# A recurrent feature-interaction tower on one core: the first two groups schedule layer 1 and the row fetches later, VectorE clears a tile in place of GpSimd, and two dense outputs move beside the last G

### Which function is being tuned?

```python
# B = 1024 samples, M = 40 fields, D = 16, three layers of H = 128
e = jnp.stack([tbl_f[ids[:, f]] for f in range(40)], axis=1)      # 40 gathered rows per sample
x = e
for k in (k0, k1, k2):                                             # k1, k2: (128, 128, 40)
    x = jnp.einsum('bhd,bmd,ohm->bod', x, e, k)
    outputs.append(jnp.sum(x, axis=-1))
h = jnp.concatenate([z, dense_ctx], axis=1)                        # (1024, 400)
h = jnp.maximum(h @ W_top1 + b_top1, 0.0)                          # 512
h = jnp.maximum(h @ W_top2 + b_top2, 0.0)                          # 256
y = h @ W_top3
```

### What does the change do?

In tile 0, groups 0 and 1 (`LATE_GROUPS`) place the next group's products, blocks, `x_high`, `x_low` and `sum_z1` at later steps; product 0, which was made a group ahead, moves into the list. GpSimd issues no gather in the first chunk and 11, 14, 14, 16 entries of index copies and gathers in the four groups of tile 0, where it was 22, 11, 11, 11. The clearing of `eBlk` and its mask column go from GpSimd to VectorE, and the clearing of `wide` on VectorE goes behind the first group's layer 1. In the last tile, dense outputs 26 and 27 leave the stream of banks: TensorE makes 26 ahead of the last `make_G` and 27 behind it, and the PSUM banks of the last outputs are assigned anew.

```diff
+LATE_GROUPS = 2
+PRODUCT_LATE = [13, 16, 19, 22, 25, 28, 31]
+BLOCK_LATE = [16, 19, 22, 25, 28, 31, 34]
+X_HIGH_LATE, X_LOW_LATE, SUM_Z1_LATE, AHEAD_LATE = 36, 37, 38, 39
+FETCHES = [FIELDS + 1, 14, 14, 16]
...
-DENSE_AT = [5 * n for n in range(DENSE_FIRST)] + [66 + 4 * n for n in range(BESIDE - DENSE_FIRST)]
+LATE = 2
+DENSE_AT = ([5 * n for n in range(DENSE_FIRST)]
+            + [66 + 4 * n for n in range(BESIDE - LATE - DENSE_FIRST)])
...
-            return (pX1, pP, Y[1], Y[3], Y[0], Y[2], Y[4])[n - BESIDE][:, 0:w]
+            return (pX1, Y[1], Y[3], Y[0], Y[2], Y[4], pP)[n - BESIDE][:, 0:w]
...
+        def is_late(T, g):
+            return is_tile(T, 0) and g < LATE_GROUPS
...
-            def group(T, g, ahead):
-                work = []
-                for a in ahead:
-                    work.append(lambda a=a: indices(T, g + a))
-                    for q in range(FIELDS):
-                        work.append(lambda a=a, q=q: gather(
-                            idx[:, (g + a) % 2, q:q + 1], (g + a) % 2, q))
-                spread = np.linspace(0, len(work), CHUNKS * ADDS + 1).astype(int).tolist()
+            def fetch(T, g):
+                return [lambda: indices(T, g)] + [
+                    lambda q=q: gather(idx[:, g % 2, q:q + 1], g % 2, q) for q in range(FIELDS)]
+
+            def group(T, g, work, first):
+                slots = CHUNKS * ADDS - first
+                spread = [0] * first + np.linspace(0, len(work), slots + 1).astype(int).tolist()
...
-                    if is_tile(T, 0) and g == 0:
-                        group(T, g, (2, 3))
+                    if start:
+                        n = sum(FETCHES[:g])
+                        group(T, g, ahead[n:n + FETCHES[g]], ADDS if g == 0 else 0)
                     else:
-                        group(T, g, (3,) if not last or g == 0 else ())
+                        group(T, g, fetch(T, g + 3) if not last or g == 0 else [], 0)
...
-            pool.memset(eBlk[:, :, :, :, :], 0.0).then_inc(blk_clear, 1)
...
-            dve.memset(wide[:, :], 0.0).then_inc(wide_clear, 1)
+            dve.memset(eBlk[:, :, :, :, :], 0.0).then_inc(blk_clear, 1)
...
+                late = is_late(T, g)
                 if nxt:
-                    for j in range(1, BLOCKS):
-                        others.append((PRODUCT_AT[j], lambda j=j: product(T, g + 1, j)))
-                    others.append((X_LOW, lambda: x_low(T, g + 1)))
-                    others.append((SUM_Z1, lambda: sum_z1(T, g + 1)))
-                if nxt2:
-                    others.append((AHEAD_AT, lambda: product(T, g + 2, 0)))
+                    for j in range(0 if late else 1, BLOCKS):
+                        others.append(((PRODUCT_LATE if late else PRODUCT_AT)[j],
+                                       lambda j=j: product(T, g + 1, j)))
+                    others.append((X_LOW_LATE if late else X_LOW, lambda: x_low(T, g + 1)))
+                    others.append((SUM_Z1_LATE if late else SUM_Z1, lambda: sum_z1(T, g + 1)))
+                if nxt2 and not is_late(T, g + 1):
+                    others.append((AHEAD_LATE if late else AHEAD_AT, lambda: product(T, g + 2, 0)))
...
-            product(0, 1, 0)
+            dve.memset(wide[:, :], 0.0).then_inc(wide_clear, 1)
...
-                    others.append((X_HIGH, lambda: x_high(T, g + 1)))
+                    others.append((X_HIGH_LATE if is_late(T, g) else X_HIGH,
+                                   lambda: x_high(T, g + 1)))
...
-            for t in range(TILE_CHUNKS - 2, TILE_CHUNKS):
-                copy_G((TILES - 1) * TILE_CHUNKS + t, TILES - 1, t)
+            copy_G(ALL_CHUNKS - 2, TILES - 1, TILE_CHUNKS - 2)
+            activate(BESIDE - 2)
+            copy_G(ALL_CHUNKS - 1, TILES - 1, TILE_CHUNKS - 1)
+            activate(BESIDE - 1)
...
-                if k == 1:
-                    pe.wait_ge(mlp_act, BESIDE)
-                if k > 1:
-                    pe.wait_ge(stt_done, STTS * (ALL_CHUNKS - 1) + BANK_M * (k - 1))
+                else:
+                    pe.wait_ge(stt_done, STTS * (ALL_CHUNKS - 1) + BANK_M * k)
...
-                    for j, at in enumerate(BLOCK_AT):
+                    for j, at in enumerate(BLOCK_LATE if is_late(T, g) else BLOCK_AT):
...
+            dense_output(BESIDE - 2)
             make_G(K, TILES - 1, TILE_CHUNKS - 1)
+            dense_output(BESIDE - 1)
```

More of the change, by code:

```diff
@@ L360, in tile @@
             def tile(T):
-                last = is_tile(T, TILES - 1)
+                start, last = is_tile(T, 0), is_tile(T, TILES - 1)
+                ahead = [what for g in range(GROUPS + 1) for what in fetch(T, g + 2)] if start else []
                 for g in range(GROUPS):
-                    if is_tile(T, 0) and g == 0:
-                        group(T, g, (2, 3))
+                    if start:
+                        n = sum(FETCHES[:g])
+                        group(T, g, ahead[n:n + FETCHES[g]], ADDS if g == 0 else 0)
                     else:
-                        group(T, g, (3,) if not last or g == 0 else ())
+                        group(T, g, fetch(T, g + 3) if not last or g == 0 else [], 0)
             pool.wait_ge(idx_in, 32)
@@ L391, in _ @@
             dve.tensor_tensor(w0flat, w0flat, w0b, ALU.add).then_inc(w0_ready, 1)
+            dve.wait_ge(blk_clear, 1)
+            dve.wait_ge(consts_in, 32)
+            for half in range(2):
+                dve.tensor_copy(eBlk[:, half, :, :, M],
+                                mask[:, None, :].to_broadcast([128, CHUNKS, CHUNK_B])
+                                ).then_inc(blk_clear, 1)
             dve.wait_ge(k1_high, 1)
```

### What does the profiler show before the change?

How to read it: one execution, slowest core, us unless ns; L and a number is a source line. 1 busy time by engine, 2 the same in 40 slices (tenths; PEclk the granted TensorE clock), 3 DMA queues, 4 the chain that set the end, 5 groups by cost and what they waited for, 6 DMA issues and landing times.

```text
span 1355.7 us, 26009 instructions
## 1 busy us (share of the span) xinstructions
PE 1304.8 (96%) x5556; PEld 979.7 (72%) x5556; DVE 1111.4 (82%) x2979; ACT 813.2 (60%) x2805; POOL 1024.0 (76%) x870
## 2 busy tenths in 40 slices
PE   2779999999999999999999999999999999999998
PEld 1457777777777777777777777777777777777786
DVE  3379999888898888888898888888988888776663
ACT  1356666666666666666666666666666666555562
POOL 7588888888887888878788878887788887643341
PEclk9899999999999999999999999999999999999999
DMA  5532222222222222222222222222222221220000
GB/s 170 196 73 67 70 70 66 53 68 63 44 64 67 69 60 57 67 57 45 65 69 69 50 65 63 54 52 66 69 65 53 67 62 43 61 50 18 3 1 1
DMA packets 136319, 83.73 MB, mean 62 GB/s; under 512 B 94191, under 2 KB 104687, under 8 KB 135936
## 3 DMA queue, kind: packets, MB, share of 16 engines
q1 hardware_dynamic: 125952, 79.89, 21.4%
q0 software_dynamic: 10240, 2.64, 2.4%
HBM read 75.91 MB, written 3.94 MB: 59 GB/s over the span
## 4 chain that ended last, share of the span: by engine, by line
PE 90%; issue 3%; POOL 3%; ACT 1%; DMA 1%; DVE 1%; SPq 0%; ACTq 0%; DVEq 0%; POOLq 0%
PE Y L711 21%; PE Y L712 21%; PE Y L713 21%; PE pX L619 13%; PE pG L631 5%; PE pP L643 5%; POOL rows L321 2%; PE pP L689 1%; ACT scaled L553 1%; PE pG L643 1%; DVE acc L437 1%; POOL acc L354 0%; PE pP L685 0%; PE pP L684 0%; PE pP L683 0%
## 5 line engine op out<-in xcount | busy, mean ns | idle before, releaser
L553 ACT ACTIVATE scaled<-Y,eT 128x128 f32<-128x128 f32 x2560 | 731.6, 371 | 487.9 <-PE Y L713 479.3
L437 DVE SCALAR_TENSOR_TENSOR acc<-Y,eT,acc 128x128 f32<-128x128 f32 x2560 | 713.0, 343 | 172.5 <-PE Y L713 125.4
L711 PE MATMUL Y<-k1H,xH 128*128 128x512 f32 x1280 | 636.1, 497 | 11.1 <-DVE acc L437 9.0
L354 POOL TENSOR_TENSOR acc<-acc,scaled 128x512 f32<-128x512 f32 x384 | 505.9, 1317 | 72.8 <-ACT scaled L553 56.1
L713 PE MATMUL Y<-k1H,xL 128*128 128x512 f32 x1280 | 507.4, 396 | 0.0
L712 PE MATMUL Y<-k1L,xH 128*128 128x512 f32 x1280 | 507.3, 396 | 0.0
L321 POOL DMA_INDIRECT rows<-in_table,idx x300 | 301.7, 1006 | 49.0 <-issue 25.0
L711 PEld LDWEIGHTS Y<-k1H,xH 128*128 128x128 f32 x1280 | 242.5, 189 | 113.2 <-issue 47.9
L350 POOL TENSOR_TENSOR acc<-scaled 128x512 f32<-128x512 f32 x128 | 175.3, 1370 | 175.4 <-ACT scaled L553 173.5
L712 PEld LDWEIGHTS Y<-k1L,xH 128*128 128x128 f32 x1280 | 243.9, 191 | 86.3 <-issue 49.8
L713 PEld LDWEIGHTS Y<-k1H,xL 128*128 128x128 f32 x1280 | 241.3, 189 | 57.1
(11 more groups left out here) (70 smaller groups left out, 287.3 us busy)
## 6 DMA issues: line engine op xcount, KB each, us to landing
prod<-e SPq DMA_DIRECT2D x224, 240.0 KB
eRep<-e SPq DMA_DIRECT2D x32, 240.0 KB
rows<-in_table,idx POOLq DMA_INDIRECT x300
eBlk<-eT SPq DMA_DIRECT2D x256, 10.0 KB
e<-rows SPq DMA_DIRECT2D x192, 20.0 KB
G<-in_k SPq DMA_DIRECT2D x1, 2560.0 KB, 11.2
mixed<-e SPq DMA_DIRECT2D x64, 40.0 KB
k<-in_k SPq DMA_DIRECT2D x1, 2560.0 KB, 8.7
```

Of the source, the lines that this page charges most:

```text
L354: pool.tensor_tensor(total, total, scaled[:, i, :], ALU.add).then_inc(add_done, 1)
L437: dve.scalar_tensor_tensor(total, Y[s % RING][:, q * H:(q + 1) * H], eT[:, g % 2, c, m:m + 1], total, ALU.mult, ALU.add).then_inc(stt_done, 1)
L553: o = act.activation(scaled[:, a, q * H:(q + 1) * H], Y[s % RING][:, q * H:(q + 1) * H], ACT.Copy, scale=eT[:, g % 2, c, m:m + 1])
L711: pe.matmul(y_, xH[:, half, x], k1H[:, w], start=True, stop=False)
```

### What were the times without the change?

| What | Value |
|---|---|
| time, median of 3 runs | 1358.61 us (1357.94 to 1361.35) |
| the profiled execution | 1357.96 us, span 1355.7 us |
| PE busy | 1304.8 us, 96% |
| DVE busy | 1111.4 us, 82% |
| ACT busy | 813.2 us, 60% |
| POOL busy | 1024.0 us, 76% |
| first bank of layer 2 (PE, L711) starts | 39.63 us |
| mean of one POOL add (L354), of one gather issue (L321) | 1317 ns, 1006 ns |
| granted TensorE clock, 40 to 50 us / 50 to 60 / 60 to 90 / 90 to 100 / after | 0.65 / 0.84 / 1.00 / 0.83 / 1.00 |

### What was predicted before the run?

TensorE was taken to be full from about 100 us to 1330 us, leaving only the ends: 1358.6 less 12 us (start, net of stalls and drain) less 1 us (end) gave 1345.6 us. Predicted 1345.5 us, range 1340 to 1351.

### Faster or slower?

Run time stayed within half a per cent, up by 0.5%.

The changed kernel takes 1366.0 us (median of 5, 1365.43 to 1368.83); the kernel before took 1359.19 us beside it (median of 5). The ratio is 1.005, with an interval of 1.0038 to 1.0061: about 6.8 us slower, where 13 us faster was forecast. The profiled execution spans 1363.5 us.

The account below looks back on a forecast made before the run.

Parts of the forecast that it names:

- What bounds the kernel: Whole kernel: TensorE never waits from about 100 us to 1330 us, so the change acts only at the two ends.
- The opening gain: Start of the kernel: first fold at about 48 us, 12 us sooner, and about 5 us from GpSimd's chunks, before losses.
- GpSimd's lighter chunks: Start, on GpSimd: a chunk with 3.7 fetches takes about 9.5 to 10 us, not 11.5; about 5 us over three chunks.
- 1 to 2 us of drain: Start: TensorE still idles in the ring of PSUM banks while the first chunk drains, perhaps at half clock; 1 to 2 us lost.
- The dense outputs at the end: End: about 1.2 us of dense products fit in TensorE's 2.22 us wait for the last x; about 1 us gained.
- The clearing of `eBlk` on VectorE: Start, on VectorE: its extra clearing was said to lie in its idle time before 30 us.
- One or two stalls of VectorE, 3 to 4 us in all: Start: rows of groups 2 and 3, now fetched just in time, stall VectorE once or twice; 3 to 4 us lost.
- The strongest way to the other side: Groups 2, 3, 4: later-fetched rows each hold VectorE up 6.3 us, 19 us in all; about 1364 us; chance of slower 0.03.

### Why was the prediction wrong?

Forecast were 1345.5 us, 1340 to 1351, and a gain; measured 1366.0 us and a loss of 6.8 us. The main cause is that the rows of groups 2, 3 and 4 are ready only after VectorE asks for their first product. VectorE waits 19.0 us for them, and TensorE 18.8 us in turn, where the kernel before had no wait of TensorE between 92 us and the end of the batch loop.

- **What bounds the kernel** (TensorE in the middle, waits only at the ends): right for the kernel before. It was read as if the middle would stay full, and the first 180 us did not.
- **The opening gain** (12 us from the first fold at about 48 us, about 5 us from GpSimd's lighter chunks, less 1 to 2 us of drain, so 15 to 16 us): right, and 2 to 3 us low. The first fold started at 47.96 us, against 60.37 before, and group 0 took 34.4 instead of 52.4 us, 18.0 us less. A group's length is taken here from one `x_low` on VectorE, near the end of a group, to the next.
- **The dense outputs at the end** (1 us): right in kind. The span behind the sixth `x_low` is 2.1 us shorter. The clearing of `eBlk` on VectorE took 2.25 us in its idle time and is seen nowhere on the path.
- **"One or two stalls of VectorE, 3 to 4 us in all"** is the step that failed. There were three, of 4.29, 8.71 and 6.01 us; with TensorE's lower clock after each, groups 1 to 3 took 28.9 us more than before (6.7, 18.9 and 3.3). Two things were missed. First, the fetch schedule was never laid against the steps at which the products are asked. Of the 14 fetches of group 1, the last gather of group 3's rows is the eleventh, which falls near the thirteenth of sixteen adds; product 0 of group 3 stands at step 39 of the same group, some 3 us later; and the way from the last gather to the product takes 11.4 us (116.42 to 127.81 us). The wait of 8.71 us follows from the source and one latency, and the kernel before showed that latency: 12.8 us from the last gather of group 2's rows (74.44 us) to their first product (87.20 us). Second, a fetch is tied to the adds: a stall of the banks stalls GpSimd (10.4 us idle at 133 us, for ScalarE), and with it the gathers of the group after.
- **The strongest way to the other side** (three groups held up by 6.3 us each, 19 us, about 1364 us) is what happened: 19.0 us of waits, 1366.0 us. It was given a chance of 0.03. It was worth more, since nothing in the rows spoke against it. That its numbers fit so closely is in part luck: the single waits were 4.29, 8.71 and 6.01 us, and the 28.9 us that groups 1 to 3 lost were met by an opening gain that was larger than forecast too.

What shows it: with layer 1 late in a third group and every fetch in place, the kernel took 1351.7 us; with two groups' rows both fetched in group 1 it took 1348.7 us; with all fetches as in the kernel before it took 1347.9 us. All three keep the late layer 1 and the changed end, and all three are faster than the kernel before (ratios 0.9942, 0.9919, 0.9916). So the new fetch schedule costs about 18 us (1366.0 against 1347.9), and the rest of the change wins about 12 us.

GpSimd's pace and the lateness of layer 1 may explain a smaller part. Group 3 of the changed kernel has no wait for rows, and takes 40.1 us with 16 fetches and a stretch at the lower clock, where it takes 36.9 us with 11 fetches. Group 1 takes 40.2 us with late layer 1 and all fetches as before, against 37.0 us in the kernel before. How much of the 28.9 us each of the three (lower clock, fuller groups, late layer 1) makes up was not taken apart.

### What carries over to other kernels?

When a transfer is started later, lay its whole way (last issue, landing, store, load back, everything ahead on the same queue) against the program step at which its data are asked for; the slack before tells how far it may move. Where transfers are issued between compute instructions of an in-order engine, a stall downstream also delays the next group's transfers. A wait removed at the start of a pipeline is only worth what the slack of the next stages leaves of it.

### What did the runs show of the hardware?

In the changed kernel each of TensorE's waits of 4.98, 8.41 and 5.37 us was followed by a stretch at the lower clock, 1.2 instead of 2.4 GHz. After the wait of 8.41 us the fp32r products started every 0.43 us instead of every 0.235 us, and the window 130 to 140 us had a granted clock of 0.82, so by an estimate from this about 1.8 us were lost in that window beside the wait. The wait of 1.61 us at 49.76 us was followed by none: the window 50 to 60 us has 1.00. With layer 1 late in a third group, a wait of only 2.41 us, which ended at 135.15 us, was followed by one: the window 135 to 140 us has 0.66.

A gather issued from GpSimd is normally issued in 0.94 us. While VectorE subtracted two fp32 tensors of 5120 columns, one took 5.50 us, and it ended 0.8 us after VectorE did. Timeline after:

```profile
19.16 5.49 DVE L407 TENSOR_TENSOR k1L<-G,k1H 128x5120 fp32r<-128x5120 f32 x1 [10.10 <-ACT k1H L501]
19.97 5.50 POOL L335 DMA_INDIRECT rows<-in_table,idx_all  x1 [0.30 <-issue]
```

The Trainium skill, "GPSIMD Engine Reference", section "1. Specifications", says that GpSimd shares its SBUF interfaces with VectorE and contends with instructions that have two SBUF inputs. This trace agrees: 5.50 us against 0.94 us.
